# The last attention turn gets a plan of its own for its filling products

**Trace summary.** The page is one execution under the profiler, slowest core; times in us unless marked ns, Lnnn a source line. Parts: engine busy times, 40 slices in busy tenths (PEclk is TensorE's granted clock), DMA queues, the critical chain, the costliest instruction groups (busy, mean ns, idle before and its releaser), DMA issues.

```text
span 2428.1 us, 40379 instructions
## 1 busy us (share of the span) xinstructions
PE 2382.8 (98%) x12028; PEld 1997.9 (82%) x12028; DVE 1440.9 (59%) x3752; ACT 1625.5 (67%) x3213; POOL 573.0 (24%) x441
## 2 busy tenths in 40 slices
PE   8999999999999999999999999999999998899998
PEld 7888888888888888888888888888888876778886
DVE  5334666666666666666666666666666677842332
ACT  4223878788887878787878878787878774422211
POOL 3002313232231313131322313132313203400000
PEclk9999999999999999999999999999999999999999
DMA  7867323334242323333332424232323325420100
GB/s 268 285 212 290 127 101 113 106 106 142 70 167 91 130 82 134 104 112 101 107 127 89 160 81 148 78 138 89 127 95 112 119 95 169 137 83 35 52 35 18
DMA packets 110934, 293.43 MB, mean 121 GB/s; under 512 B 10784, under 2 KB 27680, under 8 KB 101600
## 3 DMA queue, kind: packets, MB, share of 16 engines
q1 hardware_dynamic: 110880, 292.73, 35.8%
HBM read 208.80 MB, written 88.08 MB: 122 GB/s over the span
## 4 chain that ended last, share of the span: by engine, by line
PE 87%; DVE 4%; ACT 3%; issue 2%; DMA 2%; SPq 1%; POOL 0%; ACTq 0%; DVEq 0%; POOLq 0%
PE b_ps L260 41%; PE b_sps L260 31%; PE b_tps L1502 9%; PE b_tps L1552 2%; PE b_ps L1552 2%; PE b_tps L260 1%; ACT b_sc L964 1%; DVE c_sl L1242 1%; DMA c_sl<-in_s2p 1%; ACT b_pt L979 1%; DVE c_pk L1263 1%; ACT b_sc L958 1%; DVE b_qf L1188 0%; DVE c_pk L1253 0%; DMA b_xs<-xs_d 0%
## 5 line engine op out<-in xcount | busy, mean ns | idle before, releaser
L1217 DVE TENSOR_TENSOR b_pt<-b_tps,b_pt 128x512 fp32r<-128x512 f32 (+3 forms) x768 | 427.1, 556 | 304.5 <-ACT b_pt L979 299.4
L260 PE MATMUL b_sps<-b_kt,b_qs 128*128 128x512 f32 (+4 forms) x2304 | 497.5, 343 | 0.0
L979 ACT ACTIVATE b_pt<-b_tps 128x512 fp32r<-128x512 f32 (+3 forms) x768 | 368.5, 480 | 192.1 <-PE b_tps L1502 190.2
L260 PEld LDWEIGHTS b_sps<-b_kt,b_qs 128*128 128x128 f32 x2304 | 403.1, 188 | 54.4 <-issue 0.6
L260 PE MATMUL b_ps<-b_xs,b_wq 128*128 128x512 f32 x1536 | 441.0, 407 | 0.3 <-DMA b_xs<-xs_d 0.3
L964 ACT ACTIVATE b_sc<-b_sc,b_rinv 128x896 f32<-128x896 f32 (+7 forms) x512 | 396.0, 773 | 65.8 <-DVE b_rinv L1207 59.3
L260 PE MATMUL b_ps<-b_pt,b_vt 128*128 128x512 f32 x1584 | 434.8, 403 | 1.8 <-DVE b_ys L1228 1.2
L260 PE MATMUL b_ps<-b_wo,b_ot 128*128 128x512 f32 x1536 | 422.5, 405 | 1.2 <-DVE b_ys L1228 1.2
L958 ACT ACTIVATE b_sc<-b_sc,b_nmax 128x896 f32<-128x896 f32 (+7 forms) x512 | 394.9, 771 | 29.2 <-DVE b_nmax L1199 28.9
L1199 DVE CUSTOM_DVE_ANT_0 b_sc<-b_sps,b_mask 128x896 f32<-128x896 f32 (+7 forms) x512 | 386.7, 755 | 19.9 <-PE b_sps L260 19.8
L1502 PE MATMUL b_tps<-b_ident,b_sc 128*128 128x128 f32 x2304 | 375.5, 273 | 11.3 <-ACT b_sc L964 7.1
(11 more groups left out here) (137 smaller groups left out, 2282.6 us busy)
## 6 DMA issues: line engine op xcount, KB each, us to landing
b_xs<-xs_d SPq DMA_DIRECT2D x32, 2048.0 KB, 9.2
b_ys<-y_d SPq DMA_DIRECT2D x128, 256.0 KB, 2.6
y_d<-b_ys SPq DMA_DIRECT2D x128, 256.0 KB, 2.6
k_d<-a_ks SPq DMA_DIRECT2D x32, 512.0 KB, 4.0
v_d<-a_vs SPq DMA_DIRECT2D x32, 512.0 KB, 3.0
b_kt<-k_d SPq DMA_DIRECT2D x64, 256.0 KB, 4.4
b_vt<-v_d SPq DMA_DIRECT2D x16, 1024.0 KB, 4.8
b_wraw<-in_wqT SPq DMA_DIRECT2D x64, 256.0 KB, 2.7
```

The source lines that it names most:

```text
L260: ins = nc.tensor.matmul(out, *every[n], start=(n == 0), stop=(n == len(every) - 1))
L979: nc.scalar.activation(pt[:, u % PT_UNITS, HI, 0:nj, h * P:(h + 1) * P], tps[n % 2][:, 0:nj], ACT.Copy)\
L1217: nc.vector.tensor_tensor(pt[:, u, LO, 0:nj, h * P:(h + 1) * P], tps[n % 2][:, 0:nj], pt[:, u, HI, 0:nj, h * P:(h + 1) * P], ALU.subtract) ...
```

**Starting point.**

- median of 3 runs: 2431.09 us (2430.99 to 2436.87)
- profiled execution, its own time: 2429.89 us
- its span in the profile: 2428.1 us
- TensorE busy: 2382.8 us (98%)
- VectorE busy: 1440.9 us (59%)
- ScalarE busy: 1625.5 us (67%)
- GpSimd busy: 573.0 us (24%)
- chain that ended last: TensorE 87%, VectorE 4%, ScalarE 3%

**Task.**

```python
q = rope(x @ Wq.T)                       # 32 heads
k = key_full(x @ Wkr.T, x @ Wdk.T @ Wupk.T)  # 8 heads, repeated 4 times
v = x @ Wdk.T @ Wupv.T
attn = softmax(where(causal, q @ k.T * scale, -1e9))
x = layernorm(x + (attn @ v) @ Wo.T)
h = silu(x @ W1.T) * (x @ W3.T)          # W1, W2, W3 unpacked from 4 bits
x = layernorm(x + h @ W2.T)
```

**Patch.** The last turn gets a plan of its own. Up to step 15 it is that of the loop. From there its list holds no q0 products, value tile 4 stands ahead of output tile 3, and value tile 5 ahead of output tile 4; the matmuls for each step are 6 to 8, and 12 in step 31.

```diff
+FILL_LAST = FILL[:16] + [FILL[19], FILL[17], FILL[22], FILL[21]]
+ROOM_LAST = ROOM[:16] + [6, 6, 6, 6, 7, 7, 7, 6, 7, 7, 7, 7, 7, 8, 8, 12]
+
+
 def part_of(step):
 
     return (step >= LAG) + (step >= 16) + (step >= 24)
...
 LOOP = Plan(FILL, ROOM)
 FIRST = Plan(FILL_FIRST, ROOM_FIRST)
+LAST_TURN = Plan(FILL_LAST, ROOM_LAST)
 DONE_AT = LOOP.done_at
 
 
 def plan_of(turn):
-    return FIRST if turn == "first" else LOOP
+    return {"first": FIRST, "last": LAST_TURN}.get(turn, LOOP)
```

**Outcome.** New time over old: 0.9984, so close to no change.

| | before | after |
|---|---|---|
| median | 2433.32 us (20 runs, 2429.76 to 2436.87) | 2429.51 us (20 runs, 2426.45 to 2432.70) |
| ratio | | 0.9984, 95% interval 0.9977 to 0.9990 |
| profiled execution, its own time | 2429.89 us | 2429.98 us |
| span in the profile | 2428.1 us | 2428.2 us |

The kernel is faster by 3.8 us (2433.32 - 2429.51), inside the range and inside 0.3%. The two profiled executions don't show it in their spans: that of before, with 2429.89 us, was 3.4 us quicker than the median of its kernel, and the scores of step 16 of the last turn, ahead of which nothing was changed, already start 1.77 us later in the second (1945.30 against 1943.53 us). So what follows counts time from the start of those scores.

A forecast was written before the change was run, and what follows sets the result against it. TensorE was taken to set the time in the second half of the last attention turn, so only its idle time could be won: 2.79 and 1.98 us of waits, sum 4.8 us, giving 2426 us, range 2421 to 2431.

The forecast's parts named there:

- inside 0.3%: Whole kernel: a change within 0.3% was given a chance of 0.79, faster by over 0.3% 0.17, slower 0.04.
- small new waits: Steps 16 to 19 of the last turn: new waits of 0.5 us or so, counted against the gain.
- about 3.1 us shorter on TensorE: Steps 16 to 19 of the last turn: they get shorter by about 3.1 us, with small new waits.
- three waits ahead of the last scores, 2.79 us: Last turn: TensorE's 0.35 us for a transpose bank and 1.21 and 1.23 us for PSUM banks all go, 2.79 us.
- 5.6 us were forecast: Last scores come about 5.6 us earlier: 2.8 of waits gone, 2.9 of work put behind them.
- 1.98 us of waits at the end of the turn: TensorE's 0.70, 0.74 and 0.54 us with step 31 empty go, as twelve products fill 2.9 us there.
- the softmax chain moves along and the 1.62 us wait stays: Behind the last scores: the chain comes earlier with them, and the later 1.62 us wait doesn't grow.
- the granted clock of 0.84: The 10 us after the end-of-turn stalls: the clock may recover, up to 1.6 us more gain.
- The prediction's rival: End turn: late VectorE copies delay feed-forward weights; loses the 4.8 us and 3 more, 2434 us; slower had chance 0.04.

**Why the prediction was right in its number and wrong in its reasons.**

The prediction said 2426 us against a median of 2431.09 us, a gain of 5 us. Measured were 2429.51 us against 2433.32 us, 3.8 us (ratio 0.9984, 0.9977 to 0.9990). Sign and range held. The sum behind it did not: it was made of TensorE's waits, which turned out to be worth little, and left out the waits of VectorE, which were worth most. That the two came out alike is luck.

**The main cause.** The last turn's steps are paced by a loop between VectorE and ScalarE (maximum of the scores, exponential, copy of the transposed weights, their low part, next maximum), except where TensorE brings the scores late. Before, TensorE ran 33 filling products in steps 16 to 19, and VectorE waited 0.36 and 1.32 us for the scores of steps 18 and 19. Now it runs 24 there, and twelve stand in step 31, where TensorE had waited. The maximum of step 19 starts 1.54 us earlier for it (10.15 for 11.69 us from the scores of step 16). By the maximum of step 31 the gain is 2.56 us. With the 33 products put back in those four steps, and all else spread evenly, 1.33 us of it were lost, and 1.30 us of the 2.85 us up to stage c. Of the 1.23 us kept by then, up to 0.67 us is one copy of an output tile on VectorE that was put off until behind that maximum. The share of the four steps is the largest single part of the gain, shown by one trace of each plan; the medians are too coarse for it (that kernel took 2430.65 us against 2433.96 us of the kernel before, 3.3 us). The prediction saw these steps only as a place of small new waits ("0.5 us or so"). That wait came, 0.69 us for a query's low part, but the gain there was not in the sum, as VectorE's waits had not been read. It also had the four steps get about 3.1 us shorter on TensorE: nine products of 0.24 us are 2.2 us, and the scores of step 20 came 1.06 us earlier (11.90 for 12.96 us).

**Step failed: three waits ahead of the last scores, 2.79 us, "I take all off".** They were waits of TensorE (0.35, 1.21 and 1.23 us), and TensorE was not what paced those steps. They went, but others came: TensorE's idle time up to the last scores fell by 0.90 us, from 2.78 to 1.88 us. The last scores started 2.47 us earlier, although twelve products of 0.24 us had been moved behind them, where 5.6 us were forecast. For the two waits of 1.21 and 1.23 us, while VectorE added to the output sum y, the loop shows their worth: from the maximum of step 23 to that of step 26 it takes 11.01 us with both waits and 10.87 us without, 0.14 us. Of the rest of the gain, 0.7 us arose from step 19 to step 23. There the kernel before runs 12 products in step 21 and is late with the transposes of step 22, for which VectorE then waited (0.89 us for ScalarE's copy of them). How much of it is due to that burst and how much to the order of VectorE's copies was not taken apart. With the counts of steps 16 to 22 evened out (9, then 8 each) and nothing else changed the loop gained 0.7 us in all, and the median did not move measurably (1.0002, 0.9992 to 1.0012).

**Step failed: 1.98 us of waits at the end of the turn, filled by twelve products.** The waits went, and the fill was worth 0.2 us of the loop. With the new plan to step 25, the old unevenness behind it and step 31 empty, TensorE waited again (0.95 us the longest), and the maximum of step 31 came 0.19 us later (58.09 for 57.90 us), the clock left aside. The loop from step 26 to 31 took 22.87 us before and 22.71 us after.

**Right: the softmax chain moves along and the 1.62 us wait stays.** The prediction said that the chain behind the last scores comes earlier with them, so that TensorE's wait of 1.62 us for transposed weights, ahead of stage c, doesn't grow. It measured 1.63 us after, and 1.61 to 1.63 us in every other trace.

**Open: the clock.** The prediction gave up to 1.6 us for the granted clock of 0.84 from 2010 to 2020 us. It is 0.84 in the same ten microseconds after: the low stretch only starts four transposes later, with the first transposes of stage c (16 in 3.58 us for 3.02 us before). But the runs leave room for such a term. In all four traces in which step 31 holds no product, the last four transposes ahead of stage c took 1.09 us and the 16 behind them 2.96 to 3.03 us. In two of the three traces with twelve products there they took 0.63 and 1.91 us, some 1.5 us less. Ten runs with twelve products in step 31 but the 33 products in steps 16 to 19 list a mean clock of 0.995 or 0.996, five each; ten runs with the new plan but step 31 empty list 0.994 eight times and 0.996 twice. Their medians are alike (2430.65 and 2431.07 us), though the loop of the first is over 1 us slower. So part of the 3.8 us may come from the clock by way of the filled step 31. That isn't shown: the third trace with twelve products, that of the new kernel itself, had the low stretch. The Trainium skill, TensorE: Matmul & The Clock Gate, Part 1, says that how many matmuls run at the low clock when a kernel starts differs between runs of the same kernel. The runs here agree for the mean clock of one kernel, 0.994 to 0.996 in 20 runs.

**The loop is shown directly.** With VectorE's unpacking of feed-forward weights in steps 26 to 31 cut by about 0.5 us a step, 2.6 us in all ahead of the last maximum, the loop from step 26 to step 31 took 2.59 us less with the new plan (20.12 for 22.71 us). Up to stage c it was 1.54 us, as TensorE then set the end. With the old plan the same cut left the last scores where they were (55.68 for 55.72 us): there TensorE's 41 products of steps 26 to 30 were about as long as the loop. In the new plan VectorE was busy for 16.01 of 21.34 us and TensorE for 20.20. The Trainium skill, Perfetto Trace Analysis, Identifying the Most-Contended Engine, says to look first at the engine with the highest occupancy, and warns that for TensorE the busy share of matmuls doesn't tell how close it is to its peak. By occupancy TensorE leads here, and the traces agree with the warning: from the scores of step 26 to those of step 31 it ran 41 filling products before and 37 after, and its busy time went from 19.70 to 20.20 us. What paced the stretch in the new plan was an order of waits, not a full engine.

The prediction's rival, a loss by VectorE being late in the end turn, did not come. VectorE's copy of output tile 4 moved behind the last maximum, where VectorE had 1.95 us of idle time (1.48 us are left of it).

**What to carry to other kernels.**

Before adding up the waits of the busiest engine, follow one stage of the loop on the others: if their intervals from step to step stay the same while the busy engine's waits come and go, those waits are slack, and the waits of the others for it are what to look at. Here the larger part came from moving filling work out of steps that TensorE paced (33 products to 24) into steps that the loop paced, and the even spread gave less. Instructions in the order of the loop cost it their full length here, though their engine was busy for only 75% of the time: 2.6 us taken out, 2.59 us less, up to the point where the next engine set the pace.

**What the runs showed that was not expected.**

TensorE's clock can hide a change of this size in single traces. Two kernels with the same plan from step 23 on had the same three waits (0.70, 0.74 and 0.54 us) ahead of value tile 6; it took 5.08 us in one trace, at a granted clock of 1.00, and 6.69 us in the other, at 0.69 over 5 us around its start. Those 1.61 us are over half of what the change gave in the traces (2.56 us). From the first transposes of stage c to the end of the span, code that the change doesn't touch, it was 410.16 us before (2428.1 - 2017.94) and 411.34 us after (2428.2 - 2016.86), 1.2 us more. A gain of 0.1% is to be read from a stretch that starts and ends close to the change, and its effect on the whole time from many runs.
